# Second block, first gate and first rotation of the retention laid among the last attention outputs; its last two gated outputs split and projected sooner

## The edit

Up to four things are moved; the mathematics and nearly all instructions stay.

- At the end of the attention of batch b, TensorE gets, behind the first projections of b+1 and the last output transposes: the transposes of block 1, the gate of block 0; behind `w_transposes` of the last two pairs: q and k of block 1 and the transposes of the rotated q and k of block 0. The loop over t then begins at 1. VectorE, ScalarE get the pieces that belong to it in the same places. For that, block 1 is transposed into bank 4, and `w_transposes` and `w_project` of pair 2 go to banks 5 and 1.
- At the retention's end, the gated output of block 6 is transposed into bank 0 ahead of `p_o` of block 7, and its copy, split and projection come before the gated output of block 7. The split of block 4 comes one step earlier on VectorE, ahead of a layer norm's statistics.
- In the start-up, three of four parts of the copy `W_high` go from VectorE to ScalarE.
- Many `reach` with a count that is always above zero are written as `wait_ge`, which is the same wait.

The diff, cut (the moved text of `rope`, `gate_project` and `qk_transposes` is shown once, and the `reach` renames are left out):

```diff
-        W_IN = (0, 2, 2, 6)
-        W_OUT = (1, 0, 3, 7)
+        W_IN = (0, 2, 5, 6)
+        W_OUT = (1, 0, 1, 7)
...
+        def z_bank(t):
+
+            return bank[(0, 4)[t] if t < 2 else 6]
+
+        def y_bank(u):
+
+            return bank[0 if u == NT - 2 else 7]
...
                 if t == 0:
 
                     need(pe, x_att, b - 1, 2)
+                elif t == 1:
+
+                    need(pe, e_p, b - 1, 4 * NS)
                 else:
...
             def w_project(b, pr):
                 need(pe, *((w_T_early, b, pr + 1) if pr < 2 else (w_T, b, pr - 1)))
                 if pr == 2:
-                    need(pe, e_p, b, 4 * NS)
+                    need(pe, x_att, b, 2)
+                    if b + 1 < B:
+                        need(pe, v_cp, b + 1, 1)
...
                 need(pe, y_h, b, 4 * u + 4)
-                need(pe, x1, b, u)
+                if u == NT - 2:
+                    pe.wait_ge(fn_T, 2 * norm_at(b, 0) + 1)
+                else:
+                    need(pe, x1, b, u)
...
                 for i in range(4):
-                    mm = pe.transpose(bank[7][:, i * P:i * P + P], y[:, i * P:i * P + P], ident[:, :])
+                    mm = pe.transpose(y_bank(u)[:, i * P:i * P + P], y[:, i * P:i * P + P], ident[:, :])
...
+            def gate_project(b, t):
+
+                need(pe, gate, b, t)
+                if t == 0:
+                    need(pe, w_T_early, b - 1, 2)
+                project(b, t, 2, 1024, p_g)
+
+            def qk_transposes(b, t):
+
+                need(pe, rope_qk, b, t + 1)
+                need(pe, kq_T, b, 3 * t)
+                if t == 0:
+                    need(pe, e_p, b - 1, 4 * NS)
+                for i in range(4):
+                    mm = pe.transpose(bank[3][:, i * P:i * P + P], qkr[:, t % 2, i * P:i * P + P], ident[:, :])
+                mm.then_inc(qk_tp.sem, 1)
+
             z_transposes(0, 0)
             first_projects(0)
+            z_transposes(0, 1)
+            gate_project(0, 0)
+            qk_of(0, 1)
+            qk_transposes(0, 0)
             for b in range(B):
 
-                for t in range(NT + 1):
+                for t in range(1, NT + 1):
...
                     if 3 <= t <= NT:
                         y_project(b, t - 3)
+                    if t == NT:
+                        y_transposes(b, NT - 2)
...
+                y_project(b, NT - 2)
                 need(pe, gate, b, NT)
                 need(pe, kq_T, b, 3 * NT)
                 mix_k(b, 0, 0)
-                y_project(b, NT - 2)
                 y_transposes(b, NT - 1)
                 mix_k(b, 0, 1)
                 y_project(b, NT - 1)
...
                 if b + 1 < B:
                     first_projects(b + 1)
                 output_transposes(b, 7)
+                if b + 1 < B:
+                    z_transposes(b + 1, 1)
+                    gate_project(b + 1, 0)
                 for pr in (2, 3):
                     w_transposes(b, pr)
+                if b + 1 < B:
+                    qk_of(b + 1, 1)
+                    qk_transposes(b + 1, 0)
                 for pr in (2, 3):
                     w_project(b, pr)
...
                 for t in range(NT + 2):
                     if t == NT:
                         ln_copies(b, 0)
-                    if t + 1 < NT:
+                        y_copy(NT - 2)
+                    if 0 < t < NT - 1:
                         z_copies(b, t + 1)
...
-                    if t >= 2:
-                        need(act, y_tp, b, t - 1)
-                        need(act, p_w, b, t - 2)
-                        nc.scalar.copy(yT_parts[0], bank[7]).then_inc(y_T.sem, 1)
+                    if t >= 2 and t != NT:
+                        y_copy(t - 2)
...
                     v_copy(b + 1, 0)
+                    z_copies(b + 1, 1)
                 w_copy(2)
                 w_copy(3)
...
             def ln1_scales(b):
                 need(dve, ln1_rs, b, 2)
                 z_norms(b, 0)
+                z_norms(b, 1)
...
-                    if 3 <= t:
+                    if 3 <= t and t != 7:
                         y_lows(b, t - 3)
...
                         if t == NT:
+                            y_lows(b, NT - 2)
                             mixes(b, 0, (0,))
+                            x_out(b, NT - 2)
...
                     if t == 6:
+                        y_lows(b, 4)
                         ln_stats(b, 0)
 
-                y_lows(b, NT - 2)
-                x_out(b, NT - 2)
                 mixes(b, 0, (1,))
                 y_lows(b, NT - 1)
...
                     if s == NS and b + 1 < B:
                         z_lows(b + 1, 0)
+                        rope(b + 1, 0)
...
+                if b + 1 < B:
+                    z_lows(b + 1, 1)
+                    z_norms(b + 1, 2)
                 attention_out(2)
                 attention_out(3)
```

More of the change, by code:

```diff
@@ L214, in build @@
         s_rep = sem("s_rep")
+        s_high = sem("s_high")
         s_split = sem("s_split")
@@ L526, in store @@
                 for g in range(NG):
-                    reach(sp, x_ffn, 2 * mix_at(b, 2 + g) + 2)
+                    sp.wait_ge(x_ffn, 2 * mix_at(b, 2 + g) + 2)
                     sp.dma_start(ov[b, :, 4 * g:4 * g + 4], X_of[b % 2][:, 4 * g:4 * g + 4, :]).then_inc(stored[g].sem, 16)
@@ L624, in ln_transposes @@
                 at = norm_at(b, n)
-                reach(pe, fn_norm, 4 * at + 4)
+                pe.wait_ge(fn_norm, 4 * at + 4)
                 reach(pe, fn_T, 2 * at)
@@ L634, in ln_transposes @@
                     if n == 5 and c == 1:
-                        reach(pe, r_tanh, 2 * mix_at(b, 2) + 1)
+                        pe.wait_ge(r_tanh, 2 * mix_at(b, 2) + 1)
                     for i in range(4):
@@ L651, in mix_k @@
                 else:
-                    reach(pe, kv_r, 2 * mix_at(b, 2) + o + 1)
+                    pe.wait_ge(kv_r, 2 * mix_at(b, 2) + o + 1)
                 for c in chunks:
                     if o == 0:
-                        reach(pe, mix_b, 4 * at + c + 1)
+                        pe.wait_ge(mix_b, 4 * at + c + 1)
                     mm = pe.matmul(bank[K_BANK[q] + o], WT[:, W_K, c, o * P:o * P + P], xkT[:, c, :],
@@ L663, in mix_r @@
                 at = mix_at(b, q)
-                reach(pe, mix_b, 4 * at + 4)
+                pe.wait_ge(mix_b, 4 * at + 4)
                 reach(pe, r_tanh, 2 * at + pr - 1)
@@ L671, in mix_r @@
                     need(pe, vx_cp, min(b + 1, B - 1), 4)
-                    reach(pe, fn_T, 2 * norm_at(b, 4) + 2)
+                    pe.wait_ge(fn_T, 2 * norm_at(b, 4) + 2)
                 if q == 3:
-                    reach(pe, fn_T, 2 * norm_at(b, 5) + 2)
+                    pe.wait_ge(fn_T, 2 * norm_at(b, 5) + 2)
                 for i in tiles:
@@ L685, in mix_kv @@
                 at = mix_at(b, q)
-                reach(pe, k_sq, 2 * at + 2)
+                pe.wait_ge(k_sq, 2 * at + 2)
                 if q < 2:
@@ L802, in v_project @@
                 if pr >= 2 and b > 0:
-                    reach(pe, fn_T, 2 * norm_at(b - 1, 4) + 2)
+                    pe.wait_ge(fn_T, 2 * norm_at(b - 1, 4) + 2)
                 for i in range(2):
@@ L825, in score_rows @@
                 if c == 0:
-                    reach(pe, fn_T, 2 * norm_at(b, 3) + 2)
+                    pe.wait_ge(fn_T, 2 * norm_at(b, 3) + 2)
                 elif c > 2:
@@ L837, in max_transpose @@
                     need(pe, c_lo, b, 8)
-                    reach(pe, fn_T, 2 * (norm_at(b - 1, 5) if b > 0 else norm_at(b, 3)) + 2)
+                    pe.wait_ge(fn_T, 2 * (norm_at(b - 1, 5) if b > 0 else norm_at(b, 3)) + 2)
                 elif blk == 1:
-                    reach(pe, kv_r, 2 * (mix_at(b - 1, 3) if b > 0 else mix_at(b, 1)) + 2)
+                    pe.wait_ge(kv_r, 2 * (mix_at(b - 1, 3) if b > 0 else mix_at(b, 1)) + 2)
                 else:
@@ L853, in score_cols @@
                     if b > 0:
-                        reach(pe, r_tanh, 2 * mix_at(b - 1, 3) + 2)
+                        pe.wait_ge(r_tanh, 2 * mix_at(b - 1, 3) + 2)
                 elif LAST_USE[n] is None:
@@ L905, in w_transposes @@
                 elif pr == 2:
-                    need(pe, x_att, b, 2)
+                    need(pe, e_p, b, 4 * NS)
                 for i in range(2):
@@ L975, in _ @@
                         if u == 0:
-                            need(pe, e_p, b - 1, 4 * NS)
+                            need(pe, z_T, b, 8)
                         for pr in range(2):
@@ L985, in _ @@
                         need(pe, v_cp, b, t)
+                        if t == 1:
+                            need(pe, x_att, b - 1, 3)
                         project(b, t, 1, 512, p_v)
@@ L993, in _ @@
                         need(pe, y_h, b, 4 * u)
+                        if u == 0:
+                            need(pe, w_T, b - 1, 1)
                         for h in range(RET_HEADS):
@@ L1011, in _ @@
```

(80 more changed lines are left out.)

8 lines of the change are left out of this document (4 added, 4 removed).

## The program it belongs to

```python
x = x + retention(_layernorm(x))        # H = 4 heads, gated, scanned over the tokens
x = x + channel_mix(_layernorm(x))
x = x + attention(_layernorm(x))        # 16 heads, bias by bucket of the distance
x = x + channel_mix(_layernorm(x))
# the retention:
normed = (x - mu) * lax.rsqrt(var + EPS) * ln_w + ln_b
q, k, v, g = normed @ Wq, normed @ Wk, normed @ Wv, normed @ Wg
q = _rope(q, cos, sin) * dk ** (-0.5);  k = _rope(k, cos, sin)
# per chunk n of tokens, state S:
attn = jnp.einsum('bhid,bhjd->bhij', qn, kn) * Dmask
o = attn @ vn + (qn * cross) @ S
S = S * gC + (kn * kdec).T @ vn
o = o * lax.rsqrt((o ** 2).mean(-1, keepdims=True) + EPS) * g_norm_w
o = o * (g * jax.nn.sigmoid(g))
out = x + o.reshape(B, T, 2 * D) @ Wo
```

## Where the time went without the edit

| what | value |
|---|---|
| time, median of 3 runs | 2962.08 us (2953.65 to 2967.38) |
| the profiled execution: time, span | 2959.08 us, 2957.3 us |
| TensorE matmul (PE) busy | 2782.8 us, 94% |
| VectorE (DVE), ScalarE (ACT), GpSimd (POOL) busy | 2116.0, 1771.3, 1263.8 us |
| PE's share of the chain that ended last | 72% |
| VectorE's share of it | 14% |
| mean granted TensorE clock | 0.971 of full speed |
| 404 to 757 us, one batch's period: PE busy | 341.15 of 353.00 us |
| 391.6 to 415 us, attention's end to retention's start: PE busy, clock | 18.78 of 23.40 us, 0.93 |
| 466 to 503 us, the retention's end: PE busy, clock | 33.26 of 37.00 us, 0.95 |

### Profiler output for the unedited kernel

The page is one execution under the profiler, slowest core; times in us unless marked ns, Lnnn a source line. Parts: engine busy times, 40 slices in busy tenths (PEclk is TensorE's granted clock), DMA queues, the critical chain, the costliest instruction groups (busy, mean ns, idle before and its releaser), DMA issues.

```text
span 2957.3 us, 53193 instructions
## 1 busy us (share of the span) xinstructions
PE 2782.8 (94%) x19426; PEld 1539.7 (52%) x19426; DVE 2116.0 (72%) x4451; ACT 1771.3 (60%) x3795; POOL 1263.8 (43%) x1764
## 2 busy tenths in 40 slices
PE   4989999999999999999999999999999999999997
PEld 3743367533774337643476434864348533575334
DVE  5569945798458975589656895569945799457993
ACT  3428854388444884448744586536864378643884
POOL 2315543345343553335543354434544345433553
PEclk8989999999999999999999999999999999999999
DMA  6032000511006000150002400033000430003300
GB/s 184 21 94 44 7 25 29 117 28 37 8 29 143 16 23 8 41 131 16 30 1 58 114 16 30 1 81 91 16 30 1 104 68 16 30 29 86 58 2 15
DMA packets 71396, 139.16 MB, mean 47 GB/s; under 512 B 12752, under 2 KB 49664, under 8 KB 69984
## 3 DMA queue, kind: packets, MB, share of 16 engines
q1 hardware_dynamic: 71008, 135.72, 18.5%
q10 hardware_dynamic: 128, 0.03, 0.0%
HBM read 86.02 MB, written 38.82 MB: 42 GB/s over the span
## 4 chain that ended last, share of the span: by engine, by line
PE 72%; DVE 14%; POOL 4%; issue 4%; SPq 2%; ACT 2%; DMA 1%; POOLq 0%; DVEq 0%; ACTq 0%
PE psum L829 20%; PE psum L885 16%; DVE mx L1583 6%; PE psum L614 5%; PE psum L941 3%; PE psum L860 3%; PE psum L656 3%; PE psum L795 3%; PE psum L618 2%; PE psum L678 2%; PE psum L919 2%; PE psum L996 2%; PE psum L999 2%; POOL X L1694 1%; PE psum L694 1%
## 5 line engine op out<-in xcount | busy, mean ns | idle before, releaser
L1583 DVE TENSOR_REDUCE mx<-psum 128x1 f32<-128x512 f32 x2048 | 1265.8, 684 | 88.2 <-PE psum L829 87.7
L1303 ACT ACTIVATE Z<-psum 128x512 f32<-128x512 f32 x2048 | 1109.7, 598 | 280.7 <-PE psum L860 253.5
L1784 POOL TENSOR_TENSOR Z<-Z,W_low 128x256 f32<-128x256 f32 (+1 forms) x1152 | 713.3, 643 | 687.9 <-ACT Z L1303 681.1
L829 PE MATMUL psum<-SK,SQ 63*128 63x512 f32 x2048 | 801.0, 471 | 29.0 <-DVE mx L1583 22.9
L860 PE MATMUL psum<-SQ,SK 64*128 64x512 f32 x2048 | 759.1, 473 | 9.3 <-DMA SQ<-mrow 8.8
L885 PE MATMUL psum<-Z,Vx 128*17 128x256 f32 x8192 | 642.5, 388 | 0.4 <-POOL Z L1784 0.4
L829 PEld LDWEIGHTS psum<-SK,SQ 63*128 63x128 f32 x2048 | 330.4, 191 | 481.3 <-DVE mx L1583 360.7
L860 PEld LDWEIGHTS psum<-SQ,SK 64*128 64x128 f32 x2048 | 312.2, 189 | 80.7 <-ACT Z L1303 36.7
L885 PEld LDWEIGHTS psum<-Z,Vx 128*17 128x17 f32 x8192 | 138.3, 95 | 334.6 <-issue 274.9
L1729 POOL TENSOR_TENSOR Z<-Z 128x512 f32<-128x512 f32 x64 | 84.2, 1316 | 362.2 <-DVE Z L1507 362.2
L1694 POOL TENSOR_TENSOR X<-X,mixed 128x512 f32<-128x512 f32 x64 | 80.5, 1269 | 235.6 <-DVE mixed L1460 235.6
(11 more groups left out here) (136 smaller groups left out, 3721.3 us busy)
## 6 DMA issues: line engine op xcount, KB each, us to landing
W_low<-bias_rows SPq DMA_DIRECT2D x8, 2048.0 KB, 8.6
parts<-Z SPq DMA_DIRECT2D x32, 512.0 KB
W_low<-low_parts SPq DMA_DIRECT2D x7, 1536.0 KB, 6.7
X<-L_attn_a_x SPq DMA_DIRECT2D x8, 1024.0 KB, 5.5
SQ<-parts SPq DMA_DIRECT2D x32, 256.0 KB, 7.9
SK<-parts SPq DMA_DIRECT2D x32, 256.0 KB, 10.4
SQ<-parts SPq DMA_DIRECT2D x16, 512.0 KB, 6.6
SK<-parts SPq DMA_DIRECT2D x16, 512.0 KB, 14.6
```

Source lines behind the costliest of these rows:

```text
L829: pe.matmul(row_bank(c), SQ[rows_of(h, MAX_ROW), h // 2, i * P:i * P + P], SK[rows_of(h, MAX_ROW), h // 2, 512 * k:512 * k + 512], start=T ...
L1303: nc.scalar.activation(ring[:, n % RING, :], col_bank(n), ACT.Exp)\
L1583: nc.vector.tensor_reduce(mx2[:, blk % 2, col, k:k + 1], row_bank(2 * u + k), AX_X, ALU.max)\
L1784: nc.gpsimd.tensor_tensor(ring[:, n % RING, a:z], ring[:, n % RING, a:z], band_exp[:, 4 * hg + cols_of(s)[i], at:at + z - a], ALU.mult)\
```

## A guess before measuring

TensorE, busy 94% of the span, was taken to bound the kernel. Savings of 24 (junctions) + 28 (ends) + 4 (clock) + 2 (start-up) = 58 us from 2962 gave 2904, expected 2905 us; range 2882 to 2935 us.

## Timing with the edit

New time over old: 0.9757, so faster.

| | before | after |
|---|---|---|
| time, median | 2961.68 us (2953.65 to 2967.38, 4 runs) | 2887.66 us (2885.43 to 2889.12, 4 runs) |
| ratio of after to before, 95% interval | | 0.9757 [0.9745, 0.9769] |
| span of the profiled execution | 2957.3 us | 2887.3 us |
| mean granted TensorE clock of it | 0.971 | 0.977 |

A forecast was written before the change was run, and what follows sets the result against it.

The forecast's parts named there:

- of the 4.06 us I count 3.5, at seven junctions: 24 us: Retention's start: gate, q and k work fills TensorE's waits, and rotation and copies run under output projections; 24 us saved.
- four waits of TensorE at the retention's start: 1.00, 1.10, 0.71 and 1.25 us, for normalised outputs, next block's norm, GpSimd's rotation and ScalarE's copies.
- The discount of 0.56 us: Retention's start: of 4.06 us of TensorE waits, only 3.5 us was counted as saved at each of seven junctions.
- The clock, estimated at 0.5 us a junction, 4 us in all: After the waits the granted clock is low, 0.93 and 0.95, slowing matmuls; filling the waits adds 4 us saved.
- The retention's end, forecast at 3.5 us a batch, 28 us: Block 7's transposes begin at about 488.3 instead of 491.82, no longer behind block 6; 28 us over eight batches.
- The split of block 4 ahead of the statistics helps by little.: Retention's end: moving this split earlier gains little, since the statistics then hold up the next mask; no size given.
- The start-up, forecast at 2 us: Start-up: sharing the copy of the weights with ScalarE gains some 2 us.
- The way to the other side: Next batch's pieces on VectorE and ScalarE delay last outputs and block 7's gate factors; 1.5 us lost a batch, 2974 us; slower 0.03.

## Review

### Why the prediction was right in its direction and short in its size

The forecast was 2905 us (2882 to 2935), by 58 us saved; the kernel took 2887.66 us, 74 us less (ratio 0.9757 [0.9745, 0.9769]).

**Main cause.** TensorE bounds this kernel, and at two places of each batch it stood waiting for chains on the other engines. The change lays ready matmuls into those waits: of the 70.0 us between the two traces 42.9 us fell in the seven junctions, from the first transposes of a batch's retention to its first projection by Wo, and 26.3 us in the eight ends, from there to the last such projection. Undone and done in parts: with the pieces among the last attention outputs alone the kernel took 2915.56 us, 42.7 us less than before in the same runs (2958.28 us); with the reordered end of the retention alone it took 2933.61 us, 24.7 us less. Together that is 67.4 us, so the two parts add. That ready work in the wait is what pays was shown by moving one piece at a time: with the gate projection put behind the output transposes the wait ahead of them came back and the kernel took 2895.87 us, 8.2 us more; with the transposes of the rotated q and k put behind the output projections, these no longer covered ScalarE's copies and the kernel took 2896.81 us, 9.2 us more.

**The step that failed: "of the 4.06 us I count 3.5, at seven junctions: 24 us".** This term was the sum of four waits of TensorE at the retention's start, with a discount. The junctions gave 42.9 us in the traces, 6.1 us each. The four waits were real, but three more parts hung on them. (1) The idle time taken away is 28.1 us in all, 3.8 to 4.2 us a junction: two waits of 0.24 and 0.23 us had not been counted. The discount of 0.56 us was of the right size, since 0.74 us for the rotation of block 1 stay, where that wait had been 0.4 us in four junctions and nothing in three. (2) Each stop also lays bare the tail of the last matmul: the same four transposes take 0.67 us ahead of a stop and 0.44 us without one, six stops fewer are an estimated 1.4 us, and the busy time at full clock fell by as much, 33.66 to 32.23 us; about 10 us over seven junctions. (3) The clock, below.

**The clock, estimated at 0.5 us a junction, 4 us in all.** Too small. The granted clock averaged 0.96 of 2.4 GHz, with some time at its lower level of 1.2 GHz, in three of seven junctions before, and 1.00 in all seven after. What is left of 42.9 us after the idle time and the tails is about 4.8 us, 1.6 us for each of the three. The kernel with only the end reordered, with the same instructions in all seven junctions, had TensorE busy for 33.69 us in one at full clock and 35.21 us in one at 0.96. At the ends of the retention the clock was low in five of eight before (0.97 over 64.7 to 65.0 us) and the gain there was 3.4 to 4.0 us, against 2.4 to 2.5 us in the three at full clock; that is some 6 us more, partly inside the end's forecast.

**The retention's end, forecast at 3.5 us a batch, 28 us, all from block 7's path.** The forecast was that block 7's transposes, which stood behind block 6's split and projection, would begin right behind its gated output. The mechanism was right: they begin at 475.77 us, output done at 475.71, and over eight batches the time between the two fell by 26.6 us (27.1 to 0.5 us). The sum came out at 26.3 us, with another make-up, so that it lies near 28 us in part by luck. The way from the gated output of block 7 to the addition that the layer norm reads gave 24.6 us (60.2 to 35.6 us in eight batches), and 1.8 us were gained ahead of it. The forecast's 3.5 us a batch was read in a batch where the clock had fallen: block 6's projection took 2.32 us there and 1.69 us at full clock, and in the three of eight batches of before that ran their end at full clock block 7's transposes began 2.9 us behind the gated output, the whole way took 6.7 us, and it gave 2.3 us. And a new wait of 0.63 us arose, since the split of block 7 now came due behind a multiply-add that ran beside a product on GpSimd and took twice its time. With the split put ahead of those multiply-adds the kernel took 2881.82 us, the ends were 4.4 us shorter, and the way took 3.88 us in every batch.

**"The split of block 4 ahead of the statistics helps by little."** Wrong in size: with that split put back, the ends grew by 5.3 us and the kernel took 2892.30 us. The reason given, that the statistics then hold up the next mask, did not show: TensorE waits for no mask at the ends. Two waits for the splits of blocks 4 and 5, in most batches 0.37 and 0.27 us, go, and one of 0.21 to 0.23 us for the layer norm's values comes; with the tail of one stop fewer, 0.23 us, that makes an estimated 0.65 us a batch, and 0.66 us was measured.

**The start-up, forecast at 2 us.** The first transposes began 1.55 us sooner (44.62 to 43.07 us). In the other kernels profiled, those with the old weight split began at 44.11 and 46.53 us, those with the new one at 42.08 to 43.33 us. The sign is clear, the size was not isolated.

**The way to the other side,** that VectorE and ScalarE would hold back the last outputs and block 7's gate factors, did occur at the ends, by less than the 1.5 us a batch that it was priced at. With only the split of block 4 put back, block 7's gated output came 0.4 us a batch later than before, counted from the first projection by Wo (458.2 against 454.8 us in eight batches); the earlier split of block 4 more than made up for it, 453.0 us. The junctions show no such loss, and the stretches outside junctions and ends are 1.8 us shorter over seven batches.

### What to carry to other kernels

When the bounding engine waits at a seam between two stages, count the wait as idle time plus one exposed tail per stop (0.23 us here), and look at the granted clock behind it; the four largest waits alone (7 x 4.06 = 28.4 us) were two thirds of what the seams were worth (42.9 us). Check each batch: the same code ran at full clock in some and at a lower one in others, and durations read from one batch are not those of all. Independent work of the next stage fills the seam only if it stands ahead of the wait in the queue: a gate projection moved behind its wait cost 8.2 us, and the start of a chain moved behind the work that covered it 9.2 us.

### What the runs showed of the hardware that had not been expected

VectorE and GpSimd slowed each other. A VectorE multiply-add with two tensor operands in SBUF took 1.53 us instead of 0.74 us beside a GpSimd product that reads and writes SBUF, which took 1.60 us instead of 1.04 us; the same happened at the retention's end in each of the eight batches, the product taking 1.49 to 1.60 us. With the pair of multiply-adds moved by one place in VectorE's list, all 64 took 0.74 to 0.75 us. The Trainium skill, page "SBUF — State Buffer", section "SBUF: two separate sides", says that the two engines share a pair of ports as an exclusive lock, also for a VectorE operation with two SBUF inputs against a GpSimd operation that reads SBUF, and that the later one blocks until the first is done. The trace agrees. Of the pair, the first multiply-add began at 1175.76 us and kept its 0.74 us; the product began at 1175.80 us, behind it, and grew; the second multiply-add began at 1176.42 us, while the product ran, and grew too, ending 0.55 us after it. In each of the two overlaps it is the record that began later that is longer than it is alone. Over the eight batches the product overlapped the first multiply-add by 0.59 to 0.70 us and took the longer, 1.49 to 1.60 us, the longer the overlap.

The granted clock was not a property of the code alone: with identical instructions it was 0.96 in five junctions of the kernel with only the end reordered and 1.00 in two. In the change, where those waits are filled, it was 1.00 in all seven, and their lengths agreed within 0.03 us. Over all eight kernels traced, it fell in 8 of the 14 junctions that had 4.5 to 4.9 us of idle time and in none of the 42 that had 0.7 to 1.6 us, and in 10 of the 16 ends that had 3.5 to 3.9 us and in none of the 48 that had 1.0 to 2.2 us. These counts suggest that the shorter idle time keeps the clock up; no run changed the idle time and nothing else, and each kernel was traced once.
